# The second norm's conditioning network, computed on VectorE as dot products of weight rows with a broadcast input row

## What was changed

The weights of `t2` are laid out transposed (outputs on the partitions), so that one output tile of 128 is one VectorE instruction: multiply the 128x512 weights by the input row, which lies in all partitions, and sum along the row. There are 12 such instructions: four for the first layer, one each in blocks 3 to 6, and eight for the second, four each in blocks 9 and 10. Between the layers TensorE lays the hidden row into all partitions in block 8 (`z_row`), and ScalarE copies it to SBUF. The input row gets its own buffer. Groups 0 and 1 are loaded once the second layer's sums are there.

```diff
-AFTER_QK = [("v", 0, 0), ("v", 0, 1), ("t2", 0), ("max", 0, 0), ("max", 0, 1), ("max", 1, 0), ("v", 1, 0), ("max", 1, 1), ("v", 1, 1),
-            ("max", 2, 0), ("max", 2, 1), ("t2", 1), ("max", 3, 0), ("v", 2, 0), ("max", 3, 1), ("v", 2, 1), ("max", 4, 0), ("t2", 2),
-            ("max", 4, 1), ("mt", 0), ("max", 5, 0), ("v", 3, 0), ("max", 5, 1), ("v", 3, 1), ("max", 6, 0), ("t2", 3), ("max", 6, 1)]
+AFTER_QK = [("v", 0, 0), ("v", 0, 1), ("max", 0, 0), ("max", 0, 1), ("max", 1, 0), ("v", 1, 0), ("max", 1, 1), ("v", 1, 1),
+            ("max", 2, 0), ("max", 2, 1), ("max", 3, 0), ("v", 2, 0), ("max", 3, 1), ("v", 2, 1), ("max", 4, 0),
+            ("max", 4, 1), ("mt", 0), ("max", 5, 0), ("v", 3, 0), ("max", 5, 1), ("v", 3, 1), ("max", 6, 0), ("max", 6, 1)]
-T2_STEP = {4 + h: h for h in range(5)}
+T2_STEP = {3: (0,), 4: (1,), 5: (2,), 6: (3,), 9: (4, 5, 6, 7), 10: (8, 9, 10, 11)}
+Z_STEP = 8
-        cond_all = qb[:, 0, 0, :]
+        cond_all = sb("cond_all", [P, D])
# SP queue
-            sp.wait_ge(*ring_read("t2", 2 * KT))
+            sp.wait_ge(mod_step, 4)
             load_group(0)
             load_group(1)
# TensorE
-            def t2_layer(n):
-
-                ps, filled = ring_turn("t2", n)
-                if n == 0:
-                    pe.wait_ge(t2_in, 16)
-                    mm = mlp_layer(1, 0, ps, range(KT))
-                else:
-                    pe.wait_ge(silu_done, 2)
-                    mm = mlp_layer(1, 1, ps, [n - 1])
+            def z_row():
+
+                ps, filled = ring_turn("zrow", 0)
+                pe.wait_ge(silu_done, 2)
+                for k in range(KT):
+                    mm = nc.tensor.matmul(ps[:, k * P:(k + 1) * P], z[:, 1, k:k + 1].to_broadcast([P, P]), ident32[:, :], start=True, stop=True)
                 mm.then_inc(filled, 1)
@@
-                for _, n in within_step(b):
-                    t2_layer(n)
+                if b == Z_STEP:
+                    z_row()
# ScalarE: exponential(1) and the eight t2_part (bias, ring to y) leave
+                if b == Z_STEP - 2:
+                    exponential(1)
+                if b == Z_STEP:
+                    k, before = RING[("zrow", 0)]
+                    act.wait_ge(ring_filled[k], before + 1)
+                    nc.scalar.copy(cond_all[:, :], ring[k][:, :]).then_inc(ring_free[k], 1)
# VectorE: bias and silu(1) leave the stretch of maxima
-            nc.vector.tensor_tensor(z[:, 1, :], ring[k][:, 0:KT], vec("t2_b1"), ALU.add).then_inc(z_set, 1)
-                    if use == ("max", 0, 0):
-                        silu(1)
+            def t2_tile(n):
+                out_col = z[:, 1, n:n + 1] if n < KT else y[:, 1, n - KT:n - KT + 1]
+                nc.vector.scalar_tensor_tensor(out=mods_w[:, n, :], in0=mods_w[:, n, :], scalar=1.0, in1=cond_all[:, :], op0=ALU.mult, op1=ALU.mult, accum_out=out_col).then_inc(t2_dot, 1)
             for b in range(H):
                 if b + LEAD < H:
                     for t in range(TT):
                         head_max(b + LEAD, t)
+                if b == min(T2_STEP):
+                    dve.wait_ge(t2_in, 16)
+                if b == Z_STEP + 1:
+                    dve.wait_ge(*ring_read("zrow", 0))
+                for n in T2_STEP.get(b, ()):
+                    t2_tile(n)
+                if b == Z_STEP - 2:
+                    dve.wait_ge(t2_dot, KT)
+                    nc.vector.tensor_tensor(z[:, 1, :], z[:, 1, :], vec("t2_b1"), ALU.add).then_inc(z_set, 1)
+                if b == Z_STEP - 1:
+                    silu(1)
+                if b == max(T2_STEP) + 1:
+                    dve.wait_ge(t2_dot, 3 * KT)
+                    nc.vector.tensor_tensor(y[:, 1, :], y[:, 1, :], vec("t2_b2"), ALU.add).then_inc(mod_step, 1)
+                    dve.wait_ge(mod_step, 4)
+                    modulation(1)
                 if b in PV_STEP:
                     turn_sums(PV_STEP[b])
                     if PV_STEP[b] % 2:
                         invert_sums(PV_STEP[b] // 2)
```

More of the change, by code:

```diff
@@ L65, in ring_uses @@
     uses = [("proj", m, r, c) for m, r in PAIRS_KQ for c in range(2)]
-    uses += [use[0:2] for use in AFTER_QK if use[0] in ("mt", "t2") or use[0] == "v" and use[2] == 0]
+    uses += [use[0:2] for use in AFTER_QK if use[0] == "mt" or use[0] == "v" and use[2] == 0]
     for h in range(H):
@@ L73, in within_step @@
 def within_step(h):
-    return [("t2", n) for n in T2_STEP if T2_STEP[n] == h]
+    return [("zrow", 0)] if h == Z_STEP else []
 def after_step(h):
     return [("mt", g) for g in MT_STEP if MT_STEP[g] == h]
-AFTER_QK = [("v", 0, 0), ("v", 0, 1), ("t2", 0), ("max", 0, 0), ("max", 0, 1), ("max", 1, 0), ("v", 1, 0), ("max", 1, 1), ("v", 1, 1),
-            ("max", 2, 0), ("max", 2, 1), ("t2", 1), ("max", 3, 0), ("v", 2, 0), ("max", 3, 1), ("v", 2, 1), ("max", 4, 0), ("t2", 2),
-            ("max", 4, 1), ("mt", 0), ("max", 5, 0), ("v", 3, 0), ("max", 5, 1), ("v", 3, 1), ("max", 6, 0), ("t2", 3), ("max", 6, 1)]
+AFTER_QK = [("v", 0, 0), ("v", 0, 1), ("max", 0, 0), ("max", 0, 1), ("max", 1, 0), ("v", 1, 0), ("max", 1, 1), ("v", 1, 1),
+            ("max", 2, 0), ("max", 2, 1), ("max", 3, 0), ("v", 2, 0), ("max", 3, 1), ("v", 2, 1), ("max", 4, 0),
+            ("max", 4, 1), ("mt", 0), ("max", 5, 0), ("v", 3, 0), ("max", 5, 1), ("v", 3, 1), ("max", 6, 0), ("max", 6, 1)]
 MT_STEP = {g: HT * (g + 1) - LEAD for g in range(1, KT)}
-T2_STEP = {4 + h: h for h in range(5)}
+T2_STEP = {3: (0,), 4: (1,), 5: (2,), 6: (3,), 9: (4, 5, 6, 7), 10: (8, 9, 10, 11)}
+Z_STEP = 8
 WO_STEP = {H - 3: [(0, 0), (0, 1)], H - 2: [(1, 0), (1, 1)]}
@@ L251, in block_kernel @@
         stacked = sems("stacked", 4)
-        v_hi = sem("v_hi")
+        v_hi, t2_dot = sem("v_hi"), sem("t2_dot")
         nm_step, nm_set, mrow_in = sem("nm_step"), sem("nm_set"), sems("mrow_in", KT)
@@ L559, in _ @@
             for use in AFTER_QK:
-                {"max": score_maxima, "v": project_v, "mt": transpose_maxima, "t2": t2_layer}[use[0]](*use[1:])
+                {"max": score_maxima, "v": project_v, "mt": transpose_maxima}[use[0]](*use[1:])
             pe.wait_ge(pick_in, 16)
@@ L716, in _ @@
                 rope_high(n)
-            exponential(1)
             act.wait_ge(emb_step, 8)
@@ L722, in _ @@
                 nc.scalar.activation(xT[:, k, :], xT[:, k, :], ACT.Identity, bias=shift_bo[:, k:k + 1]).then_inc(bias_added, 1)
[L724 to L728, removed]
             def maxima_row(g):
@@ L735, in maxima_row @@
                 nc.scalar.copy(mrow[96:128, g % 2, :], ring[k][:, :].bitcast(F16)[96:128, 0:S]).then_inc(ring_free[k], 1)
-            for kind, n, *part in AFTER_QK[3:]:
+            for kind, n, *part in AFTER_QK[2:]:
                 if kind == "v" and part == [1]:
@@ L741, in _ @@
                     maxima_row(n)
-                elif kind == "t2":
-                    t2_part(n)
             def exponentials(h, k):
@@ L793, in _ @@
             squares(2, x2T, lambda k: act.wait_ge(x2_set, k + 1))
-            act.wait_ge(mod_step, 5)
+            act.wait_ge(mod_step, 6)
             modulate(1)
@@ L882, in modulation @@
                 nc.vector.tensor_scalar(y[:, i, 0:KT], y[:, i, 0:KT], 1.0, SQRT_D, ALU.add, ALU.mult).then_inc(mod_step, 1)
-                dve.wait_ge(mod_step, (2, 4)[i])
+                dve.wait_ge(mod_step, (2, 5)[i])
                 nc.vector.tensor_tensor(y[:, i, 0:KT], y[:, i, 0:KT], vec(f"w_norm{i + 1}"), ALU.mult).then_inc(mod_step, 1)
@@ L1005, in _ @@
             low(3, (3,))
-            k, before = RING[("t2", 0)]
-            dve.wait_ge(ring_filled[k], before + 1)
-            nc.vector.tensor_tensor(z[:, 1, :], ring[k][:, 0:KT], vec("t2_b1"), ALU.add).then_inc(z_set, 1)
-            dve.wait_ge(z_set, 2)
-            dve.sem_inc(ring_free[k], 1)
-            for use in AFTER_QK[3:]:
+            for use in AFTER_QK:
                 if use[0] == "max":
@@ L1055, in _ @@
                     output_low(OUT_STEP[b])
-                if b == T2_STEP[2 * KT] + 1:
-                    dve.wait_ge(*ring_read("t2", 2 * KT))
-                    modulation(1)
             group_low(0, 0)
@@ L1139, in shared_layout @@
     lay["wqkvo"] = np.stack([by_rows(a[:, QK_ORDER] if n < 2 else a).reshape(P, KT * D) for n, a in enumerate(wqkvo)], 0)
-    for i in (1, 2):
-        first, second = (by_rows(get(f"L1_cond_t{i}_w{n}")) for n in (1, 2))
-        lay[f"t{i}"] = np.concatenate([first, second.reshape(P, 2 * KT, D)], 1)
+    first, second = (by_rows(get(f"L1_cond_t1_w{n}")) for n in (1, 2))
+    lay["t1"] = np.concatenate([first, second.reshape(P, 2 * KT, D)], 1)
+    lay["t2"] = np.concatenate([by_rows(get(f"L1_cond_t2_w{n}").T) for n in (1, 2)], 1)
     gate, up = (by_rows(get("L1_cond_" + n)).reshape(P, KT, GROUPS, GF * P).transpose(2, 0, 1, 3).reshape(GROUPS, P, -1) for n in ("w_gate", "w_up"))
```

## The computation

```python
def _ada_rmsnorm(x, time_emb, weight, w1, b1, w2, b2):
    h = jax.nn.silu(time_emb @ w1 + b1)                # (512) @ (512 x 512)
    scale, shift = jnp.split(h @ w2 + b2, 2, axis=-1)  # (512) @ (512 x 1024)
    norm = x * jax.lax.rsqrt(jnp.mean(x * x, axis=-1, keepdims=True) + EPS)
    return norm * weight * (1.0 + scale[:, None, :]) + shift[:, None, :]
...
nx = _ada_rmsnorm(x, time_emb, w_norm1, t1_w1, t1_b1, t1_w2, t1_b2)
q, k, v = ...                                  # 16 heads of 32, q and k rotated
probs = jax.nn.softmax(scores, axis=-1)
x = x + attn @ wo + bo
nx = _ada_rmsnorm(x, time_emb, w_norm2, t2_w1, t2_b1, t2_w2, t2_b2)   # used here for the first time
gate = jax.nn.gelu(nx @ w_gate, approximate=False)
return x + gate * (nx @ w_up) @ w_down
```

## Baseline

| | before |
|---|---|
| time, median of 2 runs | 312.82 us (312.58 to 313.05) |
| the profiled execution's own time | 312.42 us |
| its span (slowest core, 4) | 310.6 us |
| spans of the eight cores | 308.4 to 310.6 us |
| mean granted TensorE clock, die 0 / die 1 | 0.975 / 0.972 |
| busy PE / DVE / ACT / POOL | 278.4 / 174.5 / 139.7 / 12.4 us |
| chain that ended last | PE 66%, DVE 10%, issue 9%, DMA 6%, ACT 5% |

### Its profile

One profiled execution on the slowest core, in us unless ns is written; L12 is line 12 of the kernel. 1 busy time (PEld: TensorE's weight loads), 2 busy tenths in 40 slices (PEclk: granted clock), 3 DMA queues, 4 the chain that ended last, 5 costly groups with the idle time before them and its releaser, 6 DMA issues.

```text
span 310.6 us, 3727 instructions; the slowest of 8 cores (308.4 to 310.6 us)
## 1 busy us (share of the span) xinstructions
PE 278.4 (90%) x1396; PEld 138.6 (45%) x1396; DVE 174.5 (56%) x272; ACT 139.7 (45%) x220; POOL 12.4 (4%) x26
## 2 busy tenths in 40 slices
PE   0289959999999998999998679999999999999995
PEld 0289924446554442222335524444444444444442
DVE  0195979997998669743367483634343434341113
ACT  1524667352326757678687054442424242421110
POOL 0002100000000001020100200000000000000000
PEclk9999999996999999999999559999999999999999
DMA  4999998399900420008405505144000000000003
GB/s 94 349 342 330 315 335 215 60 116 124 109 17 2 123 98 19 0 4 239 181 1 203 205 0 203 25 179 166 36 2 0 1 2 0 0 0 2 0 0 135
DMA packets 8272, 32.86 MB, mean 106 GB/s; under 512 B 1184, under 2 KB 4896, under 8 KB 6176
## 3 DMA queue, kind: packets, MB, share of 16 engines
q1 hardware_dynamic: 8256, 32.64, 38.1%
HBM read 27.92 MB, written 1.05 MB: 93 GB/s over the span
## 4 chain that ended last, share of the span: by engine, by line
PE 66%; DVE 10%; issue 9%; DMA 6%; ACT 5%; SPq 2%; POOLq 1%; POOL 1%; ACTq 0%; DVEq 0%
PE ring L410 20%; PE pair L410 14%; PE pair L615 13%; PE ring L532 7%; DVE mx L992 4%; DMA mods_w<-in_t 4%; PE pair L418 3%; PE pair L500 3%; PE pair L502 2%; DMA attn_area<-qhl 2%; PE pair L451 2%; PE ring L418 1%; SPq L297 1%; ACT osb L756 1%; DVE y L1024 1%
## 5 line engine op out<-in xcount | busy, mean ns | idle before, releaser
L410 PE MATMUL pair<-nx,attn_area 128*128 128x512 f16 x192 | 44.9, 392 | 2.4 <-DVE nx L946 2.4
L615 PE MATMUL pair<-hT,attn_area 128*128 128x512 f16 x192 | 43.7, 379 | 0.0
L992 DVE TENSOR_REDUCE mx<-pair 128x1 f32<-128x512 f32 x64 | 39.3, 681 | 7.4 <-PE pair L500 7.1
L410 PE MATMUL ring<-nx,attn_area 128*128 128x512 f16 x192 | 42.7, 379 | 0.0
L749 ACT ACTIVATE probs<-pair 128x512 f32<-128x512 f32 x64 | 33.1, 602 | 2.6 <-PE pair L502 2.4
L532 PE MATMUL ring<-probs,v 128*64 128x512 f32 x128 | 31.0, 604 | 2.0 <-ACT osb L756 2.0
L410 PEld LDWEIGHTS pair<-nx,attn_area 128*128 128x128 f16 x192 | 19.2, 101 | 26.7 <-issue 2.8
L615 PEld LDWEIGHTS pair<-hT,attn_area 128*128 128x128 f16 x192 | 18.8, 98 | 22.7
L410 PEld LDWEIGHTS ring<-nx,attn_area 128*128 128x128 f16 x192 | 18.8, 98 | 22.7
L410 PE MATMUL ring<-nx,wqkvo 128*128 128x512 f16 x96 | 23.5, 409 | 3.3 <-DVE nx L944 3.1
L810 ACT CAST hT<-qb 128x512 f16<-128x512 f32 x16 | 9.9, 617 | 32.9 <-DVE qb L1086 32.9
(11 more groups left out here) (123 smaller groups left out, 330.1 us busy)
## 6 DMA issues: line engine op xcount, KB each, us to landing
mods_w<-in_gud SPq DMA_DIRECT2D x4, 1536.0 KB, 8.3
mods_w<-in_t SPq DMA_DIRECT2D x1, 3072.0 KB, 15.7
attn_area<-qhl SPq DMA_DIRECT2D x24, 128.0 KB, 7.0
stage<-in_gud SPq DMA_DIRECT2D x2, 1536.0 KB, 8.0
probs<-in_gud SPq DMA_DIRECT2D x2, 1536.0 KB, 7.3
probs<-in_w_proj SPq DMA_DIRECT2D x4, 512.0 KB, 9.2
mods_w<-in_t SPq DMA_DIRECT2D x1, 2048.0 KB, 18.6
attn_area<-in_wqkvo SPq DMA_DIRECT2D x2, 1024.0 KB, 23.2
```

Of the source, the lines that this page charges most:

```text
L410: mm = nc.tensor.matmul(ps, lhs(p, k), rhs(q, k), start=(k == 0 and p + q == 0), stop=(k == KT - 1 and (p, q) == PARTS[-1]))
L615: mm = nc.tensor.matmul(bank[m], wdn[:, f // GF % 4, p, f % GF, m * P:(m + 1) * P], hT[:, q, f % 3, :], start=(f == 0 and p + q == 0), sto ...
L992: nc.vector.tensor_reduce(mx[:, h, t:t + 1], bank[n], AX_X, ALU.max).then_inc(bank_free[n], 1)
```

## On the chip

Run time went up by 0.51%.

| | before | after |
|---|---|---|
| time, median | 312.73 us (17 executions) | 314.28 us (18 executions) |
| ratio to before | 1 | 1.0051, 95% interval 1.0032 to 1.0069 |
| profiled execution, time / span | 312.42 / 310.6 us | 315.75 / 313.9 us |
| spans of the eight cores | 308.4 to 310.6 us | 308.9 to 313.9 us |
| busy PE / DVE / ACT | 278.4 / 174.5 / 139.7 us | 271.7 / 183.0 / 138.9 us |

What follows compares the result with a forecast made beforehand. It took the kernel to be bound by transfers of q and k until 73.7 us, then VectorE's reductions, then mostly TensorE in blocks 0 to 4. Terms -1.5 - 4 + 1 + 1.3 = -3.2 us gave 309.6 us, range 307.2 to 312.4.

Steps and rivals of the forecast that it cites:

- The passes in blocks 9 and 10: VectorE's second-layer passes in blocks 9 and 10 fall where no reductions are left; the sum gives them no cost.
- the strongest way to come out slower: First four passes stretch blocks 3 to 6, hidden row delays block 9, TensorE's clock returns later: about 315 us.
- the hidden row holding up block 9: In block 9, the hidden row's round trip causes a delay; part of the about 315 us case, no separate size.
- TensorE getting its clock back later: TensorE, idle 4.5 us before its first scores, regains its clock later; part of the about 315 us case.
- The first layer ends just before the transfers of q and k land: Before the first scores, removing the first layer's 4.3 us from TensorE gains nothing, since it was free.
- 0.7 us, perhaps 0.8 more: Stretch of maxima: 0.7 us gained from bias and SiLU leaving VectorE, perhaps 0.8 where TensorE made VectorE wait.
- About 4 us were to come back from five pieces in blocks 0 to 4: Blocks 0 to 4: TensorE goes straight from a probabilities product to the next scores, gaining about 4 us.
- VectorE was to take back about 1 us in blocks 3 to 6: Blocks 3 to 6: four added passes (2.7 us) make VectorE the limit, costing about 1 us.
- The hidden row was to cost 1.3 us: Laying out the hidden row: TensorE at most 2.0 us, ScalarE a 0.6 us copy, counted as 1.3 us.

## Review

### Why the prediction was wrong

The main cause: in block 10 the program puts four passes of VectorE (0.62 us each) in front of the two transposes that free the accumulator of the product of probabilities and v, and block 9's four passes in front of those. (The product of block n is the product of probabilities and v of that block; TensorE makes it one block later.) On the slowest core VectorE worked through them until 141.8 us, and only then did the transposes start. TensorE waited 2.8 us, on every core, and came back at the lower granted clock: the product that takes 1.9 us took 3.2 us, and the scores after it 1.3 instead of 1.0. The way from the product of block 7 to that of block 11 went from 13.2 us to 16.9 to 17.15 us, on every core. With nothing changed but block 10's four passes moved behind its transposes, it took 13.55 us on every core, at full clock, and the whole kernel went from 1.0051 to 0.9926 of the time before, which is 3.9 us less.

What the way from block 7 to block 11 had gained in length, 3.9 us on the slowest core, divides by the traces into about 2.0 us more wait, about 1.6 us from the clock, and 0.3 us between the products of blocks 7 and 8, where the matmuls stand that lay the hidden row into all partitions. The first two went when the four passes were moved, the third stayed. No run parts the clock from the wait: both came and went together.

Point by point:

- The passes in blocks 9 and 10 were put at no cost, because no reductions are left there: this step failed. It is true that no reductions are left, and VectorE is idle for about half of that time in the kernel before (4.3 of 8 us busy at 133 to 141 us). But what counted was the order on the engine. A transpose waits for everything issued in front of it, and TensorE waits for the transpose. What was priced at 0 cost 3.6 us. The prediction had named passes "placed before the transposes" as part of the strongest way to come out slower, at about 315 us, but for the four passes in blocks 3 to 6, where it cost nothing. The two other parts of that way were the hidden row holding up block 9, which cost 0.3 us, and TensorE getting its clock back later after it idled ahead of its first scores; with that idle time filled the time did not move. That its 315 us lies near the measured 314.3 us is luck.
- The first layer ends just before the transfers of q and k land, so its matmuls were free: right, within the interval. With them put back alone the ratio was 1.0031 (1.0007 to 1.0054), beside 1.0051.
- 0.7 us, perhaps 0.8 more, were to come back in the stretch of maxima, ahead of block 0, where VectorE's reductions of the first seven heads' scores set the pace: 1.0 us did on the five cores that kept their clock there. With the three pieces (of four one-column matmuls each) put back there at most 0.4 us of it went, so the 0.7 us for bias and SiLU, which left VectorE, fits. The other three cores lost 0.7 us instead, since a stretch at the lower clock costs 1.7 us. The prediction had no term for that.
- About 4 us were to come back from five pieces in blocks 0 to 4: over-sized. The way from block 0 to block 7 became 2.3 us shorter; with five pieces put back it grew by 1.95 us. Block by block, only the pieces of blocks 1 and 3 were worth their 0.9 to 1.0 us. Where block 2's and block 4's had been, TensorE now waits for ScalarE, whose exponentials queue behind its copy of the result: from the product of block 3 to that of block 4 it is 5.6 us with a piece and without.
- VectorE was to take back about 1 us in blocks 3 to 6: nothing. With these four passes cut to an eighth of their width the way was the same, 30.4 us. An average of 4.2 us of VectorE work in a block of 4.55 us was read as a limit, and there was none.
- The hidden row was to cost 1.3 us: 0.3 us. Its matmuls took 1.16 us, against 2.0 us for the like broadcast that ran at the lower clock, and most of that stood in a wait for ScalarE's copy that was there anyway.
- The clock: in the profile of the changed kernel five of eight cores lost 1.5 to 1.7 us to a stretch at the lower clock at 85 to 93 or 109 to 125 us, which no core in the profile of the kernel before had. Core 3, with it, spans 313.9 us, and core 2, without it, 308.9 us (309.2 before); of these 5.0 us the stretch is 1.7, a later landing of q and k 2.35, and a clock that fell earlier ahead of the second norm 1.1. With pieces put back in the stretch of maxima no core fell at 85 to 93 us; with pieces put back in blocks 0 to 4 none fell at 109 to 125 us. So the removed matmuls, some of which cost no time as work, may have kept the clock up there. That rests on counts from one execution of each kernel: none of 16 cores with the pieces and 14 of 48 without for the first place, where all six kernels without them have such cores; none of 16 and 10 of 48 for the second, where only three of six have, so that this one is weak. What decides which core falls, and at which of the two places, stays open.

The terms -1.0, -2.3, 0, +0.3 and +3.6 give +0.6 us for a core at full clock, where the prediction had -1.5, -4, +1, +1.3 and nothing. The median moved by 0.51%, 1.6 us. The other 1.0 us is less than one stretch at the lower clock (1.5 to 1.7 us), which some cores have and others not; no run divides it. That the time is that of the slowest core does not make a stretch count in full: timed beside the kernel before, the changed kernel with narrower first-layer passes and the one with its first layer's matmuls put back, which both take the time of the changed kernel, were 1.0 us longer in the mean of the eight cores and 1.0 to 1.1 us on the slowest.

The Trainium skill, TensorE: Matmul & The Clock Gate, section "HAM oscillation — how this bites in real kernels", describes a kernel in which TensorE waits 3 to 5 us for transfers between bursts of matmuls and starts the next burst throttled. The 3.2 us product after a wait of 2.8 us for VectorE, at granted clock 0.79 over 141 to 149 us, is the same pattern after a shorter wait.

### What to carry to other kernels

Work moved to an engine that is half idle is safe behind the instructions of that engine for which others wait: look in each block for what the engine owes to its neighbours, and put the new work after it. In front of them it depends on the slack: one pass a block cost nothing in blocks 3 to 6, ahead of transposes too, and eight within blocks 9 and 10 cost 3.6 us. Here the same four instructions, one place later, are the difference between half a per cent slower and 0.7% faster. When work leaves TensorE, look also at where it will now wait, on all cores; a wait can cost twice, once as time and once as clock, as the 2.0 and 1.6 us here.

### What the runs showed of the hardware

A pass of VectorE with two inputs in SBUF stopped while a GpSimd multiply ran. In the changed kernel, block 9 (timeline of the slowest core):

```profile
135.25 1.63 POOL L389 TENSOR_TENSOR osb<-osb,y 128x512 f32<-128x512 f32 x1 [2.27 <-DVE y L1019]
...
135.68 1.75 DVE L1034 SCALAR_TENSOR_TENSOR mods_w<-mods_w,cond_all 128x512 f32<-128x512 f32 x1
...
137.36 0.68 DVE L1034 SCALAR_TENSOR_TENSOR mods_w<-mods_w,cond_all 128x512 f32<-128x512 f32 x1
```

The pass beside the multiply took 1.75 us, its neighbour 0.68, and the multiply 1.63 us where its two others took 1.27 and 1.28. With the passes cut to 64 columns the one beside the multiply still took 1.29 us, as long as the multiply itself, where the others took 0.22: it waited for the end, and was not merely slowed. So about 1.1 us of the 3.5 us of block 9's passes is this. VectorE had no pause from there to the late transposes, so it is an estimate of 1.1 of the 2.1 us by which these came later than with block 10's passes moved (141.8 against 139.7 us); no run took it away by itself. The Trainium skill, SBUF — State Buffer, section "Who interferes with whom", says that a VectorE instruction with two SBUF inputs contends with a GpSimd instruction that reads SBUF, and that the order of issue decides which of the two blocks the other. Both runs agree: the GpSimd multiply is the longer one where a full-width pass had started before it, the pass is the longer one where the multiply had.

The sum along the row shows as a second instruction of 0.08 us behind each pass and runs in its tail: four passes in a row start 0.62 us apart. And matmuls with a single column, 0.95 us for a piece of four, may count for the clock: none of 16 cores fell at 85 to 93 us with three such pieces in the stretch of maxima, and 14 of 48 without.
